# Last stage of a four-layer kernel: where VectorE adds up the third weight group, applies the gate of the even tiles, and sums the rounded parts

**Profiler page.** One profiled execution on the slowest core, in us unless ns is written; L12 is line 12 of the kernel. 1 busy time (PEld: TensorE's weight loads), 2 busy tenths in 40 slices (PEclk: granted clock), 3 DMA queues, 4 the chain that ended last, 5 costly groups with the idle time before them and its releaser, 6 DMA issues.

```text
span 1788.8 us, 34315 instructions
## 1 busy us (share of the span) xinstructions
PE 1509.6 (84%) x9294; PEld 1104.1 (62%) x9294; DVE 1480.3 (83%) x3630; ACT 1156.0 (65%) x2387; POOL 538.0 (30%) x616
## 2 busy tenths in 40 slices
PE   0089799897778938999999999999999999999994
PEld 0033222224667826877787787887787787787773
DVE  7989878974998845788888888888888888888885
ACT  1099677865444416676777777777777776777762
POOL 3000566763243001223223223223223223223221
PEclk9999877867888968999999999999999999999997
DMA  6700456658354630112212212212212122122112
GB/s 191 242 1 0 122 171 177 193 162 289 83 148 109 159 68 24 48 39 45 59 35 47 59 35 47 58 35 47 48 46 47 39 55 47 35 59 47 35 36 36
DMA packets 105067, 144.14 MB, mean 81 GB/s; under 512 B 7713, under 2 KB 90145, under 8 KB 102706
## 3 DMA queue, kind: packets, MB, share of 16 engines
q1 hardware_dynamic: 79794, 118.32, 21.0%
q0 software_dynamic: 25216, 25.17, 10.0%
HBM read 76.36 MB, written 67.11 MB: 80 GB/s over the span
## 4 chain that ended last, share of the span: by engine, by line
PE 28%; DVE 27%; issue 16%; POOL 11%; ACT 3%; DMA 2%; DVEq 1%; POOLq 1%; SPq 0%; ACTq 0%
PE bank L1137 11%; DVE X L893 4%; POOL x L375 4%; PE bank L1203 3%; PE bank L1183 3%; POOL whi L964 3%; ACT X L1010 3%; DVE X L1275 3%; POOL ra L365 2%; DVE wlo L1316 2%; DVE X L1319 2%; DVE X L1331 2%; PE bank L1162 2%; PE bank L1166 2%; PE bank L1163 2%
## 5 line engine op out<-in xcount | busy, mean ns | idle before, releaser
L1137 PE MATMUL bank<-X 128*128 128x240 f16 (+1 forms) x5184 | 630.2, 274 | 52.7 <-DVE X L1255 39.1
L1137 PEld LDWEIGHTS bank<-X 128*128 128x128 f16 x5184 | 504.2, 99 | 141.5 <-issue 50.7
L463 PE MATMUL bank<-hbf,whi 128*128 128x480 bf16 (+2 forms) x640 | 188.4, 420 | 34.6 <-DVE hbf L671 10.4
L1010 ACT ACTIVATE X<-bank,X 128x256 f32<-128x256 f32 x256 | 117.7, 472 | 96.7 <-DVE X L1262 96.7
L893 DVE SCALAR_TENSOR_TENSOR X<-X 128x225 f32<-128x225 f32 (+1 forms) x320 | 150.4, 542 | 9.6 <-DVE X L893 8.6
L463 PEld LDWEIGHTS bank<-hbf,whi 128*128 128x128 bf16 x640 | 61.4, 110 | 131.2 <-issue 74.2
L975 POOL TENSOR_TENSOR X<-X 128x512 f16<-128x512 f32 x96 | 118.3, 1246 | 49.5 <-ACT X L1000 48.8
L1262 DVE TENSOR_REDUCE X<-bank 128x2 f32<-128x512 f32 x128 | 85.5, 687 | 51.5 <-PE bank L1183 51.3
L1203 PE MATMUL bank<-X 128*128 128x256 f32 x512 | 125.1, 388 | 1.0 <-ACT X L1026 1.0
L1018 ACT ACTIVATE X<-X 128x256 f32<-128x256 f32 x256 | 109.2, 505 | 19.7 <-DVE X L1269 19.7
L1183 PE MATMUL bank<-X 128*128 128x256 f32 x512 | 121.3, 380 | 0.3 <-DVE X L1225 0.3
(11 more groups left out here) (218 smaller groups left out, 3208.2 us busy)
## 6 DMA issues: line engine op xcount, KB each, us to landing
X<-in_x SPq DMA_DIRECT2D x32, 512.0 KB, 6.5
xin<-in_x SPq DMA_DIRECT2D x64, 256.0 KB, 2.7
x_scratch<-x SPq DMA_DIRECT2D x64, 256.0 KB, 2.1
xin<-x_scratch SPq DMA_DIRECT2D x32, 512.0 KB, 4.4
out<-x SPq DMA_DIRECT2D x32, 512.0 KB, 3.2
out<-wbuf POOLq DMA_DIRECT2D x32, 512.0 KB, 5.8
X<-in_band SPq DMA_DIRECT2D x8, 1536.0 KB, 9.7
xm_scratch<-xms SPq DMA_DIRECT2D x64, 128.0 KB, 2.4
```

The costliest lines, as they stand in the source:

```text
L463: ins = nc.tensor.matmul(o[:, :, yo, xo], w[:, n, tap, :], r[:, :, yi, xi], start=opens, stop=closes and tap == which[-1], skip_group_chec ...
L1010: nc.scalar.activation(ex[:, b, h, :], bank[:, (7, 4)[b], h * PIX:(h + 1) * PIX], ACT.Exp, bias=nmax[:, n:n + 1], accum_out=esum[:, n:n + ...
L1137: ins = nc.tensor.matmul(o[:, :, xo], w[:, 3 * g + tap, m, :], v[:, r, pair, :, e, xi], start=(part == 0 and tap == 1 and e == 0), stop=(p ...
```

**Starting point.**

| | value |
|---|---|
| median of 3 runs | 1802.55 us (1801.29 to 1805.03) |
| profiled execution: its own time, its span | 1790.4 us, 1788.8 us |
| TensorE busy (matmul) | 1509.6 us, 84% |
| VectorE busy | 1480.3 us, 83% |
| ScalarE busy | 1156.0 us, 65% |
| GpSimd busy | 538.0 us, 30% |
| last stage, one pair of steps (1400.00 to 1433.83 us) | TensorE 32.23, VectorE 29.42, ScalarE 24.67, GpSimd 9.78 us busy; granted clock 1.00 |

**Reference program.**

```python
# layer 2: attention inside each image, then a gate
v = _gn(x)                                   # group normalisation
f = softmax(theta(v)^T phi(v)); y = f g(v)
x = x + sigmoid(conv1x1(y, Wo) + bo) * v
# layer 3: quantised input, 3x3 convolution by three weight groups, quantised outputs
v  = dac(_gn(x)); fv = patches + 0.1 * patches ** 3
outs = [einsum(fv, g[i]) for i in range(3)]
mem_out = adc(outs[2]) + 4 * adc(outs[0]) + 2 * adc(outs[1])
x = x + mem_out * output_factor + bias
```

**Change tried.** The third group's `halves` and `ends` move from the even step to the end of the odd step, ahead of it by one step (lag 5 instead of 6). The gate of the even tile moves from the end of the odd step into the even step, behind the maxima of the next tile, with the two reciprocals placed between its three parts. The sum `q1` moves from the middle of the odd step to the even step, before the maxima and behind the statistics of the next batch (all four of which now run together); ScalarE's scaling of `q1` and GpSimd's accumulating store follow it, by one step each. The pipelines of VectorE, ScalarE and GpSimd drain one step longer.

```diff
--- before.py
+++ after.py
@@ -952,6 +952,11 @@
                         pool.wait_ge(s["s_gn2"], GNS * b + 9)
                         wait(pool, s["s_g2"], b * 4)
                         pool.tensor_tensor(ra4[:, 0, :], gv4[:, 0, :], neghalf[:, 0:BS_], ALU.pow).then_inc(s["s_pow2"], 1)
+                    c, rc = batch(i, j, 9), ring(j, 9)
+                    if live(c, NQ):
+                        pool.wait_ge(s["s_qs"], c + 1)
+                        pool.wait_ge(o_st[rc], 16 * (i + (j - 9) // 4) + 16)
+                        pool.dma_start(out_cb[:, bass.ds(c * BS_, BS_), :], fo[:, rc], accum_op=ALU.add).then_inc(acc_st[rc], 16)
                     return
                 b = batch(i, j, 4)
                 if live(b, NQ):
@@ -963,11 +968,6 @@
                     for n in range(BS_):
                         pool.tensor_scalar(dac[:, n * PIX:(n + 1) * PIX], quad(x3, ring(j, 4))[:, n, :], ra3[:, n:n + 1],
                                            rb4[:, 1, n:n + 1], ALU.mult, ALU.add).then_inc(s["s_dac"], 1)
-                c, rc = batch(i, j, 8), ring(j, 8)
-                if live(c, NQ):
-                    pool.wait_ge(s["s_qs"], c + 1)
-                    pool.wait_ge(o_st[rc], 16 * (i + (j - 8) // 4) + 16)
-                    pool.dma_start(out_cb[:, bass.ds(c * BS_, BS_), :], fo[:, rc], accum_op=ALU.add).then_inc(acc_st[rc], 16)
                 b, r = batch(i, j, 4), ring(j, 4)
                 if live(b, NQ):
                     for n in range(3):
@@ -975,7 +975,7 @@
                         pool.tensor_tensor(vlo[:, r, n].rearrange("p k e x -> p (k e x)"), vf[:, n].rearrange("p k e x -> p (k e x)"),
                                            vhi[:, r, n].rearrange("p k e x -> p (k e x)"), ALU.subtract).then_inc(s["s_vlo"], 1)
 
-            pipeline(pool, NT, 4, 8, 7, step)
+            pipeline(pool, NT, 4, 8, 8, step)
 
         @block.scalar
         def _(act):
@@ -1082,18 +1082,18 @@
                     turned(1)
                     normal()
                     gates()
-                    b, r = batch(i, j, 7), ring(j, 7)
-                    if live(b, NQ):
-                        act.wait_ge(s["s_sum"], b + 1)
-                        wait(act, acc_st[r], 16 * (i + (j - 7) // 4))
-                        settled(act)
-                        nc.scalar.activation(fo[:, r].rearrange("p b q -> p (b q)"), q1, ACT.Identity, bias=vecs[:, 4:5],
-                                             scale=ofs[:, 0:1]).then_inc(s["s_qs"], 1)
                     high(3, 0)
                 else:
                     evacuate(4, 0)
                     turned(0)
                     turned(1)
+                    b, r = batch(i, j, 8), ring(j, 8)
+                    if live(b, NQ):
+                        act.wait_ge(s["s_sum"], b + 1)
+                        wait(act, acc_st[r], 16 * (i + (j - 8) // 4))
+                        settled(act)
+                        nc.scalar.activation(fo[:, r].rearrange("p b q -> p (b q)"), q1, ACT.Identity, bias=vecs[:, 4:5],
+                                             scale=ofs[:, 0:1]).then_inc(s["s_qs"], 1)
                     normal()
                     gates()
                     rounded(6, 0)
@@ -1102,7 +1102,7 @@
             act.wait_ge(s["s_gready"], NG3)
             act.wait_ge(s["s_toe"], PD)
             act.wait_ge(s["s_fac"], 1)
-            pipeline(act, NT, 4, 8, 6, step)
+            pipeline(act, NT, 4, 8, 7, step)
 
         @block.tensor
         def _(pe):
@@ -1231,7 +1231,7 @@
 
             def step(t, j, i):
                 q, odd = t - 1, j % 2
-                k4, kq = (j - 1) % 4, (j - 1) % 2
+                k4 = (j - 1) % 4
 
                 def halves(lag, g):
 
@@ -1268,20 +1268,26 @@
                         dve.wait_ge(s["s_ex"], 4 * q + 2 * b + 2)
                         V.reciprocal(rsum[:, 2 * b:2 * b + 2], esum[:, 2 * b:2 * b + 2]).then_inc(s["s_rc"], 1)
 
-                def gate():
+                def gate(q, k, half, *between):
 
                     if live(q, NT):
                         dve.wait_ge(s["s_tg"], q + 1)
-                        V.scalar_tensor_tensor(tu, tg, 1.0, g2[:, kq].rearrange("p a b -> p (a b)"), ALU.add,
+                        V.scalar_tensor_tensor(tu, tg, 1.0, g2[:, half].rearrange("p a b -> p (a b)"), ALU.add,
                                                ALU.mult).then_inc(s["s_u"], 1)
+                    if between:
+                        between[0](0)
+                    if live(q, NT):
                         dve.wait_ge(s["s_u"], q + 1)
-                        wait(dve, o_st[ring(j, 2 - odd)], 16 * (i + (j - 2 + odd) // 4))
-                        wait(dve, s["s_dac"], 4 * (batch(i, j, 2 - odd) - 1))
-                        V.scalar_tensor_tensor(x3[:, k4].rearrange("p a b -> p (a b)"), tu, 0.5,
-                                               fx[:, k4].rearrange("p a b -> p (a b)"), ALU.mult, ALU.add).then_inc(s["s_x3"], 1)
+                        wait(dve, o_st[ring(j, 2)], 16 * (i + (j - 2) // 4))
+                        wait(dve, s["s_dac"], 4 * (batch(i, j, 2) - 1))
+                        V.scalar_tensor_tensor(x3[:, k].rearrange("p a b -> p (a b)"), tu, 0.5,
+                                               fx[:, k].rearrange("p a b -> p (a b)"), ALU.mult, ALU.add).then_inc(s["s_x3"], 1)
+                    if between:
+                        between[0](1)
+                    if live(q, NT):
                         dve.wait_ge(s["s_x3"], q + 1)
                         for b in range(TS_):
-                            V.bn_stats(bq[:, 1, 2 * (1 - odd) + b, :], x3[:, k4, b, :]).then_inc(s["s_gn3"], 1)
+                            V.bn_stats(bq[:, 1, 2 * half + b, :], x3[:, k, b, :]).then_inc(s["s_gn3"], 1)
 
                 def odd_step():
                     b, r = batch(i, j, 3), ring(j, 3)
@@ -1311,9 +1317,6 @@
                         V.tensor_scalar(ri, ri, QMAX, -QMAX, ALU.min, ALU.max).then_inc(s["s_clamp"], 1)
                         dve.wait_ge(s["s_clamp"], c + 1)
                         V.tensor_tensor(qa, ri[:, 1, :], ri[:, 2, :], ALU.add).then_inc(s["s_q"], 1)
-                        dve.wait_ge(s["s_q"], c + 1)
-                        wait(dve, s["s_qs"], c)
-                        V.scalar_tensor_tensor(q1, ri[:, 0, :], 2.0, qa, ALU.mult, ALU.add).then_inc(s["s_sum"], 1)
                     if live(b, NQ):
                         dve.wait_ge(s["s_k2"], b + 1)
                         V.scalar_tensor_tensor(fv[:, :, 1:HW + 1, :].rearrange("p b y x -> p b (y x)"), k2.rearrange("p (b q) -> p b q", b=BS_),
@@ -1336,25 +1339,25 @@
                         V.scalar_tensor_tensor(vf[:, 1, :, 1, :], far[:, :, 1, :], 2.0, far[:, :, 2, :], ALU.mult, ALU.add).then_inc(s["s_vf"], 1)
                         V.scalar_tensor_tensor(vf[:, 2].rearrange("p k e x -> p k (e x)"), far[:, :, 0:2, :].rearrange("p k y x -> p k (y x)"), -4.0,
                                                far[:, :, 2:4, :].rearrange("p k y x -> p k (y x)"), ALU.mult, ALU.add).then_inc(s["s_vf"], 1)
-                    gate()
+                    halves(5, 2)
+                    ends(5, 2)
 
                 def even_step():
-                    halves(6, 2)
+                    b, r = batch(i, j, 0), ring(j, 0)
+                    if live(b, NQ):
+                        dve.wait_ge(fx_ld[r], 16 * (i + j // 4) + 16)
+                        for n in range(BS_):
+                            V.bn_stats(bq[:, 0, n, :], quad(fx, r)[:, n, :]).then_inc(s["s_gn2"], 1)
+                    c = batch(i, j, 8)
+                    if live(c, NQ):
+                        dve.wait_ge(s["s_q"], c + 1)
+                        wait(dve, s["s_qs"], c)
+                        V.scalar_tensor_tensor(q1, ri[:, 0, :], 2.0, qa, ALU.mult, ALU.add).then_inc(s["s_sum"], 1)
                     top(0)
                     top(1)
-                    b, r = batch(i, j, 0), ring(j, 0)
-                    if live(b, NQ):
-                        dve.wait_ge(fx_ld[r], 16 * (i + j // 4) + 16)
-                        for n in range(2):
-                            V.bn_stats(bq[:, 0, n, :], quad(fx, r)[:, n, :]).then_inc(s["s_gn2"], 1)
-                    inverse(0)
-                    if live(b, NQ):
-                        for n in range(2, BS_):
-                            V.bn_stats(bq[:, 0, n, :], quad(fx, r)[:, n, :]).then_inc(s["s_gn2"], 1)
-                    inverse(1)
                     if live(b, NQ):
                         squares(0, s["s_gn2"], b)
-                    ends(6, 2)
+                    gate(t - 2, (j - 2) % 4, 0, inverse)
                     c = batch(i, j, 6)
                     y = yy.rearrange("p (g k r x) -> p g k r x", g=NG3, r=4, x=HW)
                     part = lambda a, n: a[:, :, n, :].rearrange("p g (k x) -> p g k x", x=HW)
@@ -1374,7 +1377,7 @@
```

(23 more changed lines are left out.)

**Forecast.** The prediction took TensorE to bound the last stage, with the chain from maxima to transposition as the next wait; 0.65 us kept in each of 32 pairs, 21 us, gave 1782 us, range 1758 to 1807.

**Effect.** New time over old: 0.9749, so faster.

The changed kernel takes 1757.9 us (median of 4 runs, 1757.11 to 1762.61) against 1803.79 us beside it: a ratio of 0.9749, 95% interval 0.9723 to 0.9775. Timed again later on another chip it gave 0.9792 (0.9759 to 0.9825). It is faster by 2 to 2.5%; 1782 us had been forecast.

What follows compares the result with a forecast made beforehand.

Steps and rivals of the forecast that it cites:

- TensorE bounds the stage: Last stage: TensorE is busy 32.23 of the 33.83 us of a pair of steps.
- its wait for the third group's additions goes: Product 4, even step: the 1.38 us wait vanishes, at most about 1.2 us in each of 32 pairs, 39 us.
- product 0 would no longer wait 0.3 us for the low parts: Odd-to-even passage: the 0.3 us wait should go, since the transform starts earlier by the sum's 1.22 us.
- the sum would stand behind GpSimd's subtractions: VectorE before the maxima: the sum falls on a pair of subtractions of 2.42 us and may lose 1.1 us.
- the transposition would then wait 0.7 us: After product 4, begun 1.6 us sooner: weighting is done near 1455.1 us, so some 0.7 us of waiting follows.
- 2.0 and 1.5 and 1.2 and 1.1: VectorE ahead of the maxima: 2.0 us additions, 1.5 statistics, 1.2 sum, and 1.1 the sum may lose to GpSimd.
- 0.2 us later: Maxima on VectorE: expected about 0.2 us later than before if the sum loses 1.1 us beside GpSimd.
- 0.65 us kept per pair, 32 times 0.65 = 21 us: Last stage: net gain taken per pair of steps after the transposition's new wait, over 32 pairs.
- The count of 32: Last stage: the number of pairs of steps by which the gain per pair was multiplied.
- The way to the other side: Sum waits for both subtractions, maxima 1.4 us later, late gate delays statistics' matmul: 1809 us; slower by over 0.2%: 0.16.

**Why the prediction was wrong in its size.**

The main cause of the measured gain is one wait of TensorE. In each even step its product 4 stood idle, 1.38 us in the pair looked at, until VectorE had done the third group's last addition (L1255 in the kernel before). That addition could have run sooner: it had started 2.93 us behind the start of the maxima, and placed directly behind them it started at 1.20 us, without a wait. It was late because it stood in VectorE's program behind the reciprocals, which wait for ScalarE's exponentials. With that one addition moved ahead of the reciprocals, and nothing else changed, the kernel took 1769.28 us instead of 1804.84, and the last stage was 28.6 us shorter, of 41.9 us that the whole change gives. Put back into the even step of the changed kernel, the additions brought 37.6 us of idle time back and made the stage 27.4 us longer. The chain of waits of the kernel before shows why it was late (start us, us, engine and line; L1010 are the exponentials, L1269 a reciprocal):

```profile
1452.55 1.57 ACT X L1010 x7
1454.11 0.02 issue
1454.14 0.06 DVE X L1269
1454.20 0.05 issue
1454.24 0.10 DVE X L1221
1454.35 0.05 issue
1454.39 0.70 DVE X L1255
1455.10 0.12 issue
1455.22 1.16 PE bank L1137 x9
```

Point by point:

- That TensorE bounds the stage and that its wait for the third group's additions goes was right: the products' idle time fell from 52.7 to 3.9 us.
- That product 0 would no longer wait 0.3 us for the low parts was right, and it was worth more than its row says: from product 0 to the scores it is 0.98 us now (1396.11 to 1397.09) and was 1.46 us (1447.53 to 1448.99). The kernel with the moved addition alone had both this wait and a new one of the transposition (0.27 and 0.21 us in their rows). Losing one of the two gives nearly all of the other 13.3 us of the stage, and it can be either: with the additions and the gate moved but the sum left in its place, product 0 waited and the transposition didn't, and the stage was as short as with the whole change.
- That the sum would stand behind GpSimd's subtractions was right in kind: it took 2.04 us instead of 1.22. It lost 0.8 us where 1.1 had been put down. It ran between the two subtractions, and the second of them waited in its turn: the two took 3.25 us instead of 2.42.
- That the transposition would then wait 0.7 us is the first mis-sized term. It waited 0.23 us. From the additions to the maxima VectorE needed 5.20 us (1394.46 to 1399.66); the forecast had 2.0 and 1.5 and 1.2 and 1.1, together 5.8. About half of the excess is the 1.1 us for the sum's loss. The rest comes from adding up busy times, rounded up: the rows of neighbouring instructions overlap by some 0.1 us, so only the distances from start to start add up. Seen from the attention's matmuls ahead of product 0 (L1166), the maxima came 0.38 us sooner than before (4.44 us behind their start, 1395.22 to 1399.66, instead of 4.82, 1446.64 to 1451.46), where 0.2 us later had been put down.
- The step that failed is "0.65 us kept per pair, 32 times 0.65 = 21 us". Its own terms, product 4 begun 1.6 us sooner less a wait of 0.7, give 0.9 us; the rest was cut off without a row to stand on. The trace has 1.49 us in the pair looked at, and 41.9 us over the stage. With 0.9 the forecast would have been 1774 us, with the measured wait of 0.23 instead of 0.7 it would have been 1759 us. The count of 32 was too high in its turn: the 39.1 us of the old wait are 29 waits, since the first pairs have no third group to add up yet. The rows of the trace over 29 pairs, 1.38 and 0.30 less 0.23, give 42 us, which is what the stage shows.
- The way to the other side, with the sum behind both subtractions and the gate late for the next statistics, did not come about: the sum waited for one subtraction only, and the gate, off the end of the odd step, took 0.68 us instead of 1.70. But the chain it names is real. With the gate put back at the end of the odd step, ahead of the additions, the maxima started 2.2 us later, the transposition waited 2.44 us, and the kernel took 1828.88 us, slower than before the change.

The sum's move is neutral. With it undone the stage took 1009.8 and 1012.2 us in two traces, with it 1013.3 and 1011.0 us. It takes away product 0's wait for the low parts, worth 0.44 us per pair from start to start, and brings the transposition's wait for its weights, worth 0.39.

The Trainium skill, in its page "SBUF — State Buffer", section "SBUF: two separate sides", says that a VectorE instruction with two SBUF inputs and a GpSimd instruction that reads SBUF exclude each other for the length of an instruction, the first to start winning. The traces agree: the gate's L1275 took 1.65 to 1.70 us beside a subtraction and 0.68 away from it, the sum 2.04 and 1.22, while L1244, which reads PSUM and SBUF, took 0.68 us beside a subtraction (1450.26, with L975 running from 1449.27 to 1451.69).

What stays open: why the medians differ by more than the stages of the traces, 45.9 us against 41.9 for the whole change and 35.6 against 28.6 for the moved addition alone. The early clock differs from run to run by enough to cover it; it wasn't held fixed.

**What to carry to other kernels.**

When the bounding engine waits on a short instruction, look at what stands ahead of that instruction in its own engine's program: a result can be late because of its neighbours' waits, and moving it by a few lines can give most of what a larger rearrangement gives (here 28.6 of 41.9 us). Then follow the next chain to the same engine, sum it by start-to-start distances, and count in how many rounds the wait occurs; a discount with no row behind it is no caution. Where kernels differ by less than the clock's spread in another stage, compare the length of the stage that was changed.

**What the runs showed of the hardware.**

Two GpSimd subtractions, issued one behind the other, do not keep VectorE out for both. In the changed kernel the first ran from 1397.50 us for 1.16 us and the second was drawn out to 2.13 us from 1398.61; the sum on VectorE, begun at 1397.70, ended at 1399.74. It got in between them: it took 2.04 us instead of 1.22, and the two subtractions 3.25 instead of 2.42, so the cost was shared, 0.8 us each.

In these runs the time goes with the granted clock of the stages ahead of the last one. In the eight traces the two last stages that began latest (685.1 and 682.4 us) had a clock of 0.69 and 0.70 from 200 to 400 us, the two that began earliest (664.6 and 665.7 us) 0.81 and 0.84. The kernel before took from 1788.25 us (mean clock 0.941) to 1810.08 us (0.920) on one chip, 1.2%.
